# An inverse deviation from logarithm, exponential and a Newton step, an integer clip after the bf16 cast, and moved heads and value tiles, in a gated cross-attention and expert kernel

## The chip, the cores and the metric

One core of one Trainium2 chip runs the whole program. The metric is the device time of one execution in microseconds (us), here the median of three. PE is TensorE, DVE is VectorE, ACT is ScalarE, POOL is GpSimd, and SP issues most transfers.

## What is computed

A block of a gated cross-attention model: 8 batches of 512 rows of 512 channels attend to 8 contexts of 1601 rows with 16 heads, and then a routed expert network with a shared part follows. Two layer norms and three fake quantisations to int8 matter here.

```
def _layernorm(x, axis=-1, eps=1e-05):
    m = jnp.mean(x, axis=axis, keepdims=True)
    v = jnp.var(x, axis=axis, keepdims=True)
    return (x - m) / jnp.sqrt(v + eps)
...
def _qdq(x):
    s = jnp.maximum(jnp.max(jnp.abs(x), axis=-1, keepdims=True) / 127.0, 1e-08)
    return jnp.clip(jnp.round(x / s), -127.0, 127.0) * s
...
    q = _qdq(x) @ _qdq(wq).T + bq
    kv = cond @ wkv.T + bkv
    attn = jax.nn.softmax(jnp.einsum('bnhd,bmhd->bhnm', q, k) * scale, axis=-1)
    o = jnp.einsum('bhnm,bmhd->bnhd', attn, v).reshape(B, N, C)
    out = _qdq(o) @ _qdq(wp).T + bp
...
x = x + jnp.tanh(g_xattn[0]) * _L0_xattn_ref(_layernorm(x, axis=-1), ctx_2048, ...)
x = x + jnp.tanh(g_ffn[0]) * _L0_ffn_ref(_layernorm(x, axis=-1), ...)
```

## The kernel before, in words

**The main loop.** The softmax runs over 8 batches, 4 groups of 4 heads in each (`GROUPS`), and 13 steps in each group (`KT`; a step is 128 rows of the context, the last one 65). In a step PE makes 4 score tiles of 128x512 (L981) into two PSUM banks, ACT takes their exponentials (L1223), POOL adds these into an accumulator for the softmax's sum (L1778), and PE multiplies them with the value rows `v_sb` (L997).

**The work laid between.** Everything else is spread over these steps by tables of step numbers at the head of the program, as tiles that go through a ring of four PSUM banks (`r_all`, 128x512 each). In steps 3 to 11 these are the 64 maximum tiles of the group that comes next: PE makes a trial score (L894) and DVE reduces it to a row maximum (L1447). After them, at the end of step 12, stand the transpose of the row maxima (`maxT`, L899) and then the next group's queries (L873, L1429 to L1436). A value tile (`v`, L855, twelve matmuls; DVE adds the bias in L1420) is made six steps ahead of its use: six of the next batch's in group 3, the other seven in group 0, at the steps that `V_AT` lists. A group's heads (`oT`: four transposes on PE, L904, then DVE's copy and maximum, L1472 and L1475) are turned in the group that follows.

**The parts of a batch.** The x-part of batch b+1 stands in groups 1 and 2 of batch b, twelve numbered places from group 1's step 8 on: statistics, deviation (`X_STD`, ACT, a square root, L1111), its inverse and the shift (`X_RSTD`, DVE, L1354 and L1356, group 1 step 10), normalising, maxima, scale, rounding (ACT, L1124), clip (DVE, L1363, 128x512 in f32, four tiles) and the cast to bf16 integers (ACT, L1131). The o-part of batch b-1 stands in group 0 of batch b: scale (`O_SCALE`, DVE, L1391, L1303, L1305), rounding, clip, integers, their transposes (`oiT`), and the output tiles `y` (L1458 to L1463 on DVE). The h-part of batch b-1, the second layer norm, stands in steps 1 to 4 of group 1. A helper on each engine walks through these lists in program order; DVE does a step's tiles first and the part's own work after them.

**Order.** All of it is written out by hand: each engine runs its instructions in the order of the program and waits on counters. In a step with maxima the fill tiles are dealt out behind the 4 exponentials (`fill_after`). The last batch's o-part and its second layer norm lie behind the loop, in the tail, ahead of the routing of the experts.

**Sets of functions.** Exponential, square root, tanh and sigmoid are functions of ACT; the profile has an ACT_TABLE_LOAD on a line ahead of the function for which it changes the set.

Of the kernel before, what the change touches and what calls it, by code (L numbers as in the profile page):

```python
# [136 lines left out]
def fill_tiles(b, g, kt):  # L137
# [150 lines left out]
def build(nc, x, ctx_in, g_xattn, g_ffn, wq, bq, wkv, bkv, wp, bp, gate_w, gate_bias, w1, w2, w3,  # L288
# [15 lines left out]
    with ctx:  # L304
# [39 lines left out]
        std = sb("std", [P, TT], FP32)  # L344
# [154 lines left out]
        x_std_ready = sem("x_std_ready")  # L499
        h_var_ready = sem("h_var_ready")  # L500
        h_std_ready = sem("h_std_ready")
# [7 lines left out]
        x_clipped = sem("x_clipped")  # L509
        o_clipped = sem("o_clipped")  # L510
# [60 lines left out]
        def _(sp):  # L571
# [129 lines left out]
            sp.wait_ge(x_quantised, B * TT)  # L701
# [51 lines left out]
        def _(pe):  # L753
# [75 lines left out]
            def tile(key):  # L829
# [28 lines left out]
                elif kind == "xT":  # L858
                    pe.wait_ge(x_quantised, (b + 1) * TT)
# [45 lines left out]
                elif kind == "oiT":  # L905
                    pe.wait_ge(o_quantised, (b + 1) * TT)
# [190 lines left out]
        def _(act):  # L1097
            act.wait_ge(small_in, 8 * DMA)
            act.wait_ge(rounder_ready, 1)
            nc.scalar.activation(tanhs[:, :], tanhs[:, :], ACT.Tanh).then_inc(tanh_ready, 1)  # L1100
            for w, name in enumerate(("wkT", "wvT")):
# [6 lines left out]
            def deviations(ready, count, done):  # L1108
# [18 lines left out]
            def integers(src, tiles, ready, count, done):  # L1127

                for t in tiles:
                    act.wait_ge(ready, count + t + 1)  # L1130
                    nc.scalar.activation(q_int[:, t, :], src[:, t, :], ACT.Identity, bias=rounder[:, 1:2]).then_inc(done, 1)  # L1131

            def x_part(b, at):

                for half, tiles in enumerate(HALF_TILES):
# [105 lines left out]
            for b, g, kt in steps():  # L1241
# [21 lines left out]
            copy_heads(B * GROUPS - 1)  # L1263
            for key in [("hT", 0, c) for c in range(DC)] + [("logitsT", 0), ("logits", 0)]:
# [26 lines left out]
        def _(dve):  # L1291
# [67 lines left out]
            def clip_rows(src, tiles, ready, count, done):  # L1359

                for t in tiles:
                    dve.wait_ge(ready, count + t + 1)
                    V.tensor_scalar(src[:, t, :], src[:, t, :], ROUND + 127.0, ROUND - 127.0, ALU.min, ALU.max).then_inc(done, 1)  # L1363

            def x_part(b, at):
# [9 lines left out]
                elif at == X_RSTD:  # L1375
                    inverse_std(x_std_ready, b + 1, x_rstd_ready)
# [8 lines left out]
                elif at in X_CLIP:  # L1385
                    clip_rows(xin, HALF_TILES[X_CLIP.index(at)], x_rounded, b * TT, x_clipped)

            def o_part(b, at):
# [6 lines left out]
                elif at in O_CLIP:  # L1395
# [480 lines left out]
```

## Time and profile before

| | |
|---|---|
| time, median of 3 runs | 2870.08 us (2868.71 to 2871.27) |
| the profiled execution | 2870.21 us |
| its span, first to last instruction | 2868.3 us |
| granted TensorE clock, mean | 0.975 |
| busy PE, DVE, POOL, ACT | 2598.3, 2017.7, 1896.6, 1376.6 us |
| first exponential of the loop / end of the last | 123.1 / 2250.3 us |

The profiled execution's time is 1.9 us above its span, which lies outside the first and the last instruction. The loop takes three quarters of the span, and in it each engine's work is paced by steps of 3 to 9 us, so that shares over the whole span say little; the prediction reads single steps. In the rows below the first number of a timeline row is the start in the span, the second is from the start of the first to the end of the last of its instructions, and a bracket is idle time of the engine just before them with what ended it.

### The profile page before, as it was taken

Reading aid. Unit: us, or ns where it says so; the run is one execution under the profiler, and the core shown is the slowest. Engines: PE = TensorE matmul, PEld = TensorE weight load, DVE = VectorE, ACT = ScalarE, POOL = GpSimd, SP = SyncE. Lnnn points to the kernel's source line nnn. Section 1 sums busy time; section 2 is a strip of 40 time slices with the busy share of each in tenths; the row PEclk is TensorE's granted clock in tenths of the full one; section 3 lists DMA queues with packets and bytes.
Section 4 is the critical chain, followed back from the end, with each engine's and each line's share of the span. In section 5 each row is a group of like instructions: output and inputs, shape, how many; then the busy total and the mean of one; then the engine's idle time right before and its main releaser. Section 6 shows DMA issues by size and latency. Waiting matters only on the chain.

```text
span 2868.3 us, 43843 instructions
## 1 busy us (share of the span) xinstructions
PE 2598.3 (91%) x14884; PEld 1094.6 (38%) x14924; DVE 2017.7 (70%) x3990; ACT 1376.6 (48%) x2468; POOL 1896.6 (66%) x1616
## 2 busy tenths in 40 slices
PE   6798999899989999998999899989999788987887
PEld 4333433333333333333333343334332234434766
DVE  5688678867877777778777877786787866672222
ACT  4156556645664466456555655665555421110111
POOL 1287777777668677867786778777778543434556
PEclk8999999999999999999999999999999899998999
DMA  4112112211221022103111211221112123426994
GB/s 149 32 49 57 26 38 79 59 26 36 79 61 41 18 86 66 46 9 104 48 38 45 79 37 38 78 57 26 38 53 88 53 97 133 132 67 200 308 257 73
DMA packets 146479, 215.63 MB, mean 75 GB/s; under 512 B 24857, under 2 KB 78105, under 8 KB 146257
## 3 DMA queue, kind: packets, MB, share of 16 engines
q1 hardware_dynamic: 130352, 195.92, 22.8%
q0 software_dynamic: 15904, 16.91, 3.2%
q8 instruction: 120, 1.97, 0.3%
q14 instruction: 103, 0.84, 0.1%
HBM read 126.49 MB, written 34.24 MB: 56 GB/s over the span
## 4 chain that ended last, share of the span: by engine, by line
PE 54%; DVE 18%; issue 10%; POOL 6%; DMA 6%; ACT 3%; SPq 1%; POOLq 0%; DVEq 0%; ACTq 0%
DVE piece_max L1447 10%; PE r_all L855 9%; PE o_ps L997 9%; PE s_ps L981 8%; PE r_all L884 8%; PE r_all L894 6%; POOL prob_acc L1778 5%; DMA out_rows<-probs,slot_init 4%; PE r_all L944 3%; PE r_all L965 2%; PE sum_ps L1010 2%; ACT probs L1223 2%; PE r_all L1083 1%; PE sum_ps L1018 1%; PE r_all L873 1%
## 5 line engine op out<-in xcount | busy, mean ns | idle before, releaser
L1778 POOL TENSOR_TENSOR prob_acc<-prob_acc,probs 128x512 f32<-128x512 f32 x1196 | 1502.0, 1291 | 220.0 <-ACT probs L1223 219.2
L1223 ACT ACTIVATE probs<-s_ps 128x512 f32<-128x512 f32 (+1 forms) x1664 | 935.9, 596 | 678.0 <-PE s_ps L981 620.8
L1447 DVE TENSOR_REDUCE piece_max<-r_all 128x1 f32<-128x400 f32 (+1 forms) x2048 | 1026.3, 566 | 84.8 <-PE r_all L894 79.9
L894 PE MATMUL r_all<-k_flat,q_stack 96*128 96x400 f16 (+1 forms) x2048 | 582.8, 338 | 92.3 <-DVE piece_max L1447 30.9
L981 PE MATMUL s_ps<-q_stack,k_flat 97*128 97x512 f16 (+1 forms) x1664 | 611.0, 387 | 14.7 <-ACT probs L1223 12.2
L997 PE MATMUL o_ps<-probs,v_sb 128*32 128x512 f32 (+1 forms) x3328 | 447.1, 609 | 2.2 <-ACT probs L1223 1.9
L981 PEld LDWEIGHTS s_ps<-q_stack,k_flat 97*128 97x128 f16 (+1 forms) x1664 | 159.3, 99 | 536.5 <-ACT probs L1223 365.9
L1775 POOL COPY prob_acc<-probs 128x512 f32<-128x512 f32 x128 | 73.0, 615 | 410.1 <-ACT probs L1223 404.9
L894 PEld LDWEIGHTS r_all<-k_flat,q_stack 96*128 96x128 f16 x2048 | 200.3, 98 | 371.4 <-DVE piece_max L1447 159.8
L1807 POOL DMA_INDIRECT slot_rows<-payload,slot x128 | 130.2, 1017 | 191.1 <-DVE slot L1672 124.6
L1441 DVE SCALAR_TENSOR_TENSOR k_pair<-r_all,bk_col,k_pair 128x400 f16<-128x400 f32 (+1 forms) x128 | 80.8, 633 | 150.3 <-ACT k_pair L1178 149.8
L1420 DVE TENSOR_TENSOR v_sb<-r_all,pair_rows 128x512 f32<-128x512 f32 (+1 forms) x97 | 67.0, 691 | 157.2 <-PE r_all L855 157.0
L1835 POOL DMA_INDIRECT out_rows<-probs,slot_init x64 | 99.8, 1560 | 82.2 <-DMA out_rows<-probs,slot_init 44.9
L1178 ACT ACTIVATE k_pair<-r_all,bk_col 128x400 f16<-128x400 f32 (+1 forms) x128 | 76.6, 598 | 138.4 <-PE r_all L884 136.8
L1482 DVE RECIPROCAL sum_sb<-sum_ps 128x512 f32<-128x512 f32 x32 | 107.4, 3357 | 13.6 <-PE sum_ps L1018 13.6
L944 PE MATMUL r_all<-k_flat 128*128 128x512 f16 x336 | 92.1, 416 | 27.0 <-DVE sum_sb L1622 20.0
L1728 DVE TENSOR_SCALAR probs<-r_all,slot_init,tanhs 128x512 f32<-128x512 f32 x32 | 25.9, 810 | 125.5 <-DMA out_rows<-probs,slot_init 92.3
L884 PE MATMUL r_all<-ctx_hi,wkv_hi 128*128 128x400 f16 (+1 forms) x512 | 108.3, 333 | 0.0
L855 PE MATMUL r_all<-wkv_hi,ctx_hi 128*128 128x512 f16 (+1 forms) x388 | 100.4, 380 | 8.4 <-DVE ctx_lo L1413 5.3
L884 PE MATMUL r_all<-ctx_hi,wkv_lo 128*128 128x400 f16 (+1 forms) x512 | 107.8, 333 | 0.0
L884 PE MATMUL r_all<-ctx_lo,wkv_hi 128*128 128x400 f16 (+1 forms) x512 | 107.8, 333 | 0.0
L997 PEld LDWEIGHTS o_ps<-probs,v_sb 128*32 128x32 f32 (+1 forms) x3328 | 65.5, 108 | 107.6 <-issue 68.8
(268 smaller groups left out, 2981.2 us busy)
## 6 DMA issues: line engine op xcount, KB each, us to landing
k_flat<-k_pair SPq DMA_DIRECT2D x384, 100.1 KB, 2.2
ctx_raw<-in_ctx SPq DMA_DIRECT2D x96, 256.0 KB, 3.0
xin<-in_x SPq DMA_DIRECT2D x16, 1024.0 KB, 5.7
q_stack<-q_hi SPq DMA_DIRECT2D x256, 32.0 KB, 1.9
x_rows<-xin SPq DMA_DIRECT2D x8, 1024.0 KB, 4.6
h_rows<-work SPq DMA_DIRECT2D x8, 1024.0 KB, 5.0
v_sb<-x_rows SPq DMA_DIRECT2D x8, 1024.0 KB, 6.3
out_rows<-v_sb SPq DMA_DIRECT2D x8, 1024.0 KB, 5.3
```

The costliest lines, as they stand in the source:

```text
L855: last = nc.tensor.matmul(ps[0:w, :], a[:, c, t * P:t * P + w], wt[:, 1, c, :], start=(n == 0), stop=(n == 3 * DC - 1))
L884: last = nc.tensor.matmul(ps[:, 0:w], wt[:, 0, c, g * P:(g + 1) * P], a[:, c, at:at + w], start=(n == 0), stop=(n == 3 * DC - 1))
L894: last = nc.tensor.matmul(ps[:, 0:w], q_stack[0:KSPLIT, g % 2, j, qt * P:(qt + 1) * P], k_stack[0:KSPLIT, g % 2, j, at:at + w], start=True ...
L944: last = nc.tensor.matmul(ps[:, :], wt[:, c, f * P:(f + 1) * P], h[:, c, :], start=(n == 0), stop=(n == 3 * DC - 1))
L981: nc.tensor.matmul(s_ps[j % SBANKS][0:w, :], k_stack[:, g % 2, j, kt * P:kt * P + w], q_stack[:, g % 2, j, :], start=True, stop=True).then ...
L997: last = nc.tensor.matmul(o_ps[j * DH:(j + 1) * DH, :], v_sb[0:w, kt, h * DH:(h + 1) * DH], probs[0:w, slot, j, :], start=(kt == 0), stop= ...
L1223: nc.scalar.activation(probs[0:w, slot, j, :], s_ps[j % SBANKS][0:w, :], ACT.Exp).then_inc(probs_ready, 1)
L1447: V.reduce_max(piece_max[:, j * TT + qt, i:i + 1], ps[:, 0:PIECE[i]], X_AXIS).then_inc(free_of(*key), 1)
L1482: V.reciprocal(sum_sb[:, :], sum_ps[:, :]).then_inc(sums_inverted, 1)
L1778: last = G.tensor_tensor(prob_acc[:, j, :], prob_acc[:, j, :], probs[:, slot, j, :], ALU.add)
L1807: G.indirect_dma_start(out=slot_scr, out_offset=bass.IndirectOffsetOnAxis(ap=slot[:, t, k:k + 1], axis=0), in_=payload[:, t, k, :], in_off ...
L1835: G.indirect_dma_start(out=out, out_offset=bass.IndirectOffsetOnAxis(ap=e_slots[:, e, 0:1].bitcast(I32), axis=0), in_=e_y[e % 2][:, h * HA ...
```

## The change

Four things change. (1) The deviation: ACT's square root becomes a logarithm of variance plus epsilon and an exponential of -0.5 times it (a first value of 1/sqrt), and DVE's reciprocal becomes three instructions of a Newton step. The sets of functions are loaded by hand: one at the start for tanh, one that holds logarithm and exponential for the loop, and three more in the tail. (2) The clip: ACT's cast to integers follows its rounding directly, and DVE clips the bf16 integers afterwards, all four tiles in one instruction of 128x2048. Whatever waited for the integers now waits for that clip; SP's reload of the row buffer `xin` waits only for the cast. (3) Numbers of steps: the x-part's casts one place earlier and its clip at place 12 (group 2 step 5), the o-part's scale from step 3 to 4, its casts from steps 7 and 8 to 6 and 7, its clip at step 8 (before: 5 and 6), late heads from step 10 to step 12 of group 1, and value tiles 10, 11 and 12 from steps 7, 8 and 10 to 8, 10 and 11. (4) In group 0 a step's value tile now stands behind its other tiles, and on DVE behind the o-part too.

```
-V_AT = {6: 1, 7: 2, 8: 4, 9: 5, 10: 7, 11: 8, 12: 10}
+V_AT = {6: 1, 7: 2, 8: 4, 9: 5, 10: 8, 11: 10, 12: 11}
...
-X_ROUND, X_CLIP, X_INT = (9, 10), (10, 11), (11, 12)
-O_SCALE, O_ROUND, O_CLIP, O_INT, O_TURN, Y_AT = 3, (4, 5), (5, 6), (7, 8), 9, 10
-H_STD, H_RSTD, H_NORM, LATE_HEADS = 1, 2, (3, 4), 10
+X_ROUND, X_INT, X_CLIP = (9, 10), (10, 11), 12
+O_SCALE, O_ROUND, O_INT, O_CLIP, O_TURN, Y_AT = 4, (4, 5), (6, 7), 8, 9, 10
+H_STD, H_RSTD, H_NORM, LATE_HEADS = 1, 2, (3, 4), KT - 1
...
     if g == 0 and b:
-        tiles += [("v", b, t) for t in V_AT if V_AT[t] == kt]
         tiles += head_tiles(b - 1, GROUPS - 1) if kt == 2 else []
...
+        tiles += [("v", b, t) for t in V_AT if V_AT[t] == kt]
...
+            nc.scalar.preload_act_table_set("exp_and_others")
             nc.scalar.activation(tanhs[:, :], tanhs[:, :], ACT.Tanh).then_inc(tanh_ready, 1)
+            nc.scalar.preload_act_table_set("natural_log_exp_and_others")
...
                 act.wait_ge(ready, count)
-                nc.scalar.activation(std[:, :], mv[:, :, 1], ACT.Sqrt, bias=eps[:, :]).then_inc(done, 1)
+                nc.scalar.activation(log_var[:, :], mv[:, :, 1], ACT.Ln, bias=eps[:, :]).then_inc(var_logged, 1)
+                act.wait_ge(var_logged, n)
+                nc.scalar.activation(root[:, :], log_var[:, :], ACT.Exp, scale=-0.5).then_inc(done, 1)
...
                 dve.wait_ge(done, n)
-                step.mark(V.reciprocal(rstd[:, :], std[:, :]))
+                step.mark(V.scalar_tensor_tensor(out=newton[:, :], in0=mv[:, :, 1], scalar=EPS, in1=root[:, :],
+                                                 op0=ALU.add, op1=ALU.mult))
+                step.settle()
+                step.mark(V.scalar_tensor_tensor(out=newton[:, :], in0=newton[:, :], scalar=-0.5, in1=root[:, :],
+                                                 op0=ALU.mult, op1=ALU.mult))
+                step.settle()
+                step.mark(V.scalar_tensor_tensor(out=rstd[:, :], in0=newton[:, :], scalar=1.5, in1=root[:, :],
+                                                 op0=ALU.add, op1=ALU.mult))
                 step.settle()
...
-            def clip_rows(src, tiles, ready, count, done):
...
-                    V.tensor_scalar(src[:, t, :], src[:, t, :], ROUND + 127.0, ROUND - 127.0, ALU.min, ALU.max).then_inc(done, 1)
+            def clip_integers(ready, b, done):
...
+                dve.wait_ge(ready, (b + 1) * TT)
+                V.tensor_scalar(q_int[:, :, :], q_int[:, :, :], 127.0, -127.0, ALU.min, ALU.max).then_inc(done, 1)
...
-                for key in early_tiles(b, g, kt) + lead_tiles(b, g, kt) + fill_tiles(b, g, kt):
+                fill = fill_tiles(b, g, kt)
+                last = [key for key in fill if key[0] == "v"] if g == 0 and kt > 2 else []
+                for key in early_tiles(b, g, kt) + lead_tiles(b, g, kt) + fill[:len(fill) - len(last)]:
                     tile(key)
...
+                for key in last:
+                    tile(key)
...
-            for at in (O_SCALE,) + O_CLIP:
-                o_part(B - 1, at)
+            o_part(B - 1, O_SCALE)
...
             for part in routing:
                 part(0)
+            o_part(B - 1, O_CLIP)
```

How the instructions stand at three places, before and after. Names: `piece_max<-r_all` is the reduction of a maximum tile, `v_sb` a value tile's bias, `so` and `inv` the o-part's scale, `work` and `q_int` what is clipped, `o_ps` the heads' product. Line numbers behind the change differ by some 16 on DVE and 3 on PE.

The first place is DVE in steps 3 to 8 of group 0 of a batch; this is the order before:

```order
L1447 TENSOR_REDUCE piece_max<-r_all 128x1 x7
L1391 TENSOR_REDUCE amax<-head_max 128x4
L1303 TENSOR_SCALAR so<-amax 128x4
L1305 RECIPROCAL inv<-so 128x4
L1447 TENSOR_REDUCE piece_max<-r_all 128x1 x7
L1420 TENSOR_TENSOR v_sb<-r_all,pair_rows 128x512
L1447 TENSOR_REDUCE piece_max<-r_all 128x1 x7
L1420 TENSOR_TENSOR v_sb<-r_all,pair_rows 128x512
L1363 TENSOR_SCALAR work<-work 128x512 x2
L1447 TENSOR_REDUCE piece_max<-r_all 128x1 x7
L1363 TENSOR_SCALAR work<-work 128x512 x2
L1447 TENSOR_REDUCE piece_max<-r_all 128x1 x7
```

And after:

```order
L1463 TENSOR_REDUCE piece_max<-r_all 128x1 x14
L1407 TENSOR_REDUCE amax<-head_max 128x4
L1313 TENSOR_SCALAR so<-amax 128x4
L1315 RECIPROCAL inv<-so 128x4
L1436 TENSOR_TENSOR v_sb<-r_all,pair_rows 128x512
L1463 TENSOR_REDUCE piece_max<-r_all 128x1 x7
L1436 TENSOR_TENSOR v_sb<-r_all,pair_rows 128x512
L1463 TENSOR_REDUCE piece_max<-r_all 128x1 x21
L1379 TENSOR_SCALAR q_int<-q_int 128x2048
L1436 TENSOR_TENSOR v_sb<-r_all,pair_rows 128x512
```

The scale has moved behind step 4's maxima and directly ahead of a value tile, the four f32 clips between the maxima of steps 5 to 7 are gone, and one clip stands ahead of the value tile of step 8.

The second place is DVE in steps 9 to 12 of group 1, from the last statistics on. Before:

```order
L1447 TENSOR_REDUCE piece_max<-r_all 128x1 x14
L1472 COPY work<-r_all 128x4x128
L1475 TENSOR_REDUCE head_max<-work 128x4
L1354 RECIPROCAL rstd<-std 128x4
L1356 SCALAR_TENSOR_TENSOR shift<-mv,rstd 128x4
L1447 TENSOR_REDUCE piece_max<-r_all 128x1 x8
L1451 TENSOR_REDUCE row_max<-piece_max 128x16
L1379 TENSOR_REDUCE amax<-xin 128x1 x2
```

And after:

```order
L1463 TENSOR_REDUCE piece_max<-r_all 128x1 x14
L1364 SCALAR_TENSOR_TENSOR newton<-mv,root 128x4
L1367 SCALAR_TENSOR_TENSOR newton<-newton,root 128x4
L1370 SCALAR_TENSOR_TENSOR rstd<-newton,root 128x4
L1373 SCALAR_TENSOR_TENSOR shift<-mv,rstd 128x4
L1463 TENSOR_REDUCE piece_max<-r_all 128x1 x8
L1467 TENSOR_REDUCE row_max<-piece_max 128x16
L1488 COPY work<-r_all 128x4x128
L1491 TENSOR_REDUCE head_max<-work 128x4
L1395 TENSOR_REDUCE amax<-xin 128x1 x2
```

The heads have moved behind the row maximum, and ahead of the last eight maxima four small instructions with two inputs stand in place of the heads, the reciprocal and the shift.

The third place is PE at the end of the same group, step 12. Before:

```order
L981 MATMUL s_ps<-q_stack,k_flat 65x512 x2
L997 MATMUL o_ps<-probs,v_sb 32x512 x4
L981 MATMUL s_ps<-q_stack,k_flat 65x512 x2
L899 MATMUL r_all<-ident,row_max 16x128
L873 MATMUL r_all<-qT_int,wqT 128x512 x4
```

And after:

```order
L984 MATMUL s_ps<-q_stack,k_flat 65x512 x2
L902 MATMUL r_all<-ident,row_max 16x128
L1000 MATMUL o_ps<-probs,v_sb 32x512 x4
L984 MATMUL s_ps<-q_stack,k_flat 65x512 x2
L907 MATMUL r_all<-ident,oT_sb 128x128 x4
L876 MATMUL r_all<-qT_int,wqT 128x512 x4
```

The transpose of the row maxima (`row_max`) has moved ahead of the step's value products and of its last two score tiles, and the heads' transposes (`oT_sb`) stand ahead of the queries.

## Rows read from the trace of the kernel before

**Rows 1.** The profile's page: busy time, share and instructions of each engine.

```profile
PE 2598.3 (91%) x14884; PEld 1094.6 (38%) x14924; DVE 2017.7 (70%) x3990; ACT 1376.6 (48%) x2468; POOL 1896.6 (66%) x1616
```

**Rows 2.** Single steps of batch 3: window, length, then busy us of each engine.

```profile
core 0: us, PE busy (x) PEld busy (x) DVE busy (x) ACT busy (x) POOL busy (x), PEclk, DMA share, GB/s
944.73:952.76 8.03, 6.81 (x33) 2.36 (x33) 6.33 (x14) 3.79 (x6) 6.07 (x5) 1.00 0.00 0
962.80:970.89 8.09, 6.80 (x33) 2.37 (x33) 6.60 (x13) 3.61 (x7) 8.09 (x8) 1.00 0.00 0
989.09:994.99 5.90, 5.13 (x25) 1.40 (x23) 5.80 (x12) 2.29 (x4) 5.23 (x4) 1.00 0.00 0
1158.50:1164.28 5.78, 5.78 (x33) 2.32 (x31) 4.16 (x9) 2.30 (x5) 4.95 (x4) 1.00 0.00 0
1179.02:1182.49 3.47, 3.47 (x20) 1.06 (x19) 3.46 (x9) 2.30 (x5) 3.47 (x3) 1.00 0.02 5
1008.00:1014.36 6.36, 6.32 (x37) 2.70 (x35) 4.36 (x3) 5.88 (x9) 5.75 (x7) 1.00 0.21 48
1067.60:1073.92 6.32, 6.32 (x40) 3.10 (x39) 4.96 (x4) 3.26 (x7) 6.32 (x8) 1.00 0.11 27
```

**Rows 3.** Groups by line on ACT: count, busy us, mean ns, idle before.

```profile
L1111 ACT ACT_TABLE_LOAD x16 | 20.5, 1283 | 0.3
L1223 ACT ACT_TABLE_LOAD x15 | 19.2, 1283 | 3.2 <-PE s_ps L981 3.1
```

**Rows 4.** Timeline of DVE in group 0: the o-part's scale, and two f32 clips.

```profile
945.95 1.20 DVE L1303 TENSOR_SCALAR so<-amax 128x4 f32<-128x4 f32 x1
...
963.71 2.02 DVE L1363 TENSOR_SCALAR work<-work 128x512 f32<-128x512 f32 x2
```

**Rows 5.** Group 1: one line of DVE, then timelines of DVE and of POOL.

```profile
L1356 DVE SCALAR_TENSOR_TENSOR shift<-mv,rstd x16: 163/836/1012, 34.6 to 2326.5; 128x4 f32<-128x4 f32 x16
...
1018.34 1.54 DVE L1447 TENSOR_REDUCE piece_max<-r_all 128x1 f32<-128x401 f32 x3 [2.23 <-PE r_all L894]
...
1050.58 0.68 DVE L1472 COPY work<-r_all 128x512 f32<-128x512 f32 x1
...
1052.23 1.01 DVE L1356 SCALAR_TENSOR_TENSOR shift<-mv,rstd 128x4 f32<-128x4 f32 x1
1053.16 3.93 DVE L1447 TENSOR_REDUCE piece_max<-r_all 128x1 f32<-128x401 f32 x8
...
1045.80 12.33 POOL L1778 TENSOR_TENSOR prob_acc<-prob_acc,probs 128x512 f32<-128x512 f32 x10 [1.58 <-ACT probs L1223]
```

**Rows 6.** Timeline of PE: the late heads, then the end of group 1.

```profile
1049.49 0.60 PE L904 MATMUL r_all<-ident,oT_sb 128*128 128x128 f32 x4
...
1055.93 1.06 PE L997 MATMUL o_ps<-probs,v_sb 128*32 128x512 f32 x8
1057.39 0.89 PE L981 MATMUL s_ps<-q_stack,k_flat 97*65 97x512 f16 x2 [0.40 <-ACT probs L1223]
```

**Rows 7.** Group 2, the x-part's clips on DVE and casts on ACT: timelines.

```profile
1083.56 1.92 DVE L1363 TENSOR_SCALAR xin<-xin 128x512 f32<-128x512 f32 x2
...
1089.45 0.76 DVE L1363 TENSOR_SCALAR xin<-xin 128x512 f32<-128x512 f32 x2
...
1088.70 1.33 ACT L1131 ACTIVATE q_int<-xin,rounder 128x512 bf16<-128x512 f32 x2
```

**Rows 8.** The tail behind the loop: timelines of DVE, PE and ACT.

```profile
2271.03 0.43 DVE L1363 TENSOR_SCALAR work<-work 128x512 f32<-128x512 f32 x1 [5.96 <-ACT work L1124]
...
2273.49 2.49 DVE L1640 TENSOR_TENSOR k_pair<-probs,k_flat 128x512 f16<-128x512 f32 x4
...
2276.08 2.29 PE L944 MATMUL r_all<-k_flat 128*128 128x512 f16 x5 [6.99 <-issue]
...
2267.24 0.67 ACT L1197 CAST k_flat<-r_all 128x512 f16<-128x512 f32 x1
```

**Rows 9.** Timeline of DVE: a query tile's bias while POOL adds without a pause.

```profile
919.98 2.67 DVE L1432 TENSOR_SCALAR qf<-qf,bq_col 128x512 f32<-128x512 f32 x1
```

More of the change, by code:

```diff
@@ L343, in build @@
         mv = sb("mv", [P, TT, 2], FP32)
-        std = sb("std", [P, TT], FP32)
+        root = sb("root", [P, TT], FP32)
+        log_var = sb("log_var", [P, TT], FP32)
+        newton = sb("newton", [P, TT], FP32)
         rstd = sb("rstd", [P, TT], FP32)
@@ L498, in build @@
         x_var_ready = sem("x_var_ready")
-        x_std_ready = sem("x_std_ready")
+        x_root_ready = sem("x_root_ready")
+        var_logged = sem("var_logged")
         h_var_ready = sem("h_var_ready")
-        h_std_ready = sem("h_std_ready")
+        h_root_ready = sem("h_root_ready")
         x_rstd_ready = sem("x_rstd_ready")
@@ L508, in build @@
         o_rounded = sem("o_rounded")
-        x_clipped = sem("x_clipped")
-        o_clipped = sem("o_clipped")
+        x_integral = sem("x_integral")
+        o_integral = sem("o_integral")
         x_quantised = sem("x_quantised")
@@ L1106, in _, with deviations @@
             nc.scalar.copy(gateT[:, :, :].rearrange("p c e -> p (c e)"), ps[:, 0:DC * E]).then_inc(free_of("setup", "gateT"), 1)
-            def deviations(ready, count, done):
+            def deviations(n, ready, count, done):
                 act.wait_ge(ready, count)
-                nc.scalar.activation(std[:, :], mv[:, :, 1], ACT.Sqrt, bias=eps[:, :]).then_inc(done, 1)
+                nc.scalar.activation(log_var[:, :], mv[:, :, 1], ACT.Ln, bias=eps[:, :]).then_inc(var_logged, 1)
+                act.wait_ge(var_logged, n)
+                nc.scalar.activation(root[:, :], log_var[:, :], ACT.Exp, scale=-0.5).then_inc(done, 1)
             def normalised(dst, tiles, ready, count, done):
@@ L1125, in rounded, with integers @@
                                          bias=rounder[:, 0:1]).then_inc(done, 1)
-            def integers(src, tiles, ready, count, done):
+            def integers(src, tiles, rounded_already, count, done):
                 for t in tiles:
-                    act.wait_ge(ready, count + t + 1)
+                    act.wait_ge(rounded_already, count + t + 1)
                     nc.scalar.activation(q_int[:, t, :], src[:, t, :], ACT.Identity, bias=rounder[:, 1:2]).then_inc(done, 1)
@@ L1148, in o_part @@
                     if at == O_INT[half]:
-                        integers(work, tiles, o_clipped, b * TT, o_quantised)
+                        integers(work, tiles, o_rounded, b * TT, o_integral)
             def h_part(b, at):
@@ L1271, in _ @@
                     if key == ("logitsT", 1):
-                        deviations(h_var_ready, B, h_std_ready)
+                        nc.scalar.preload_act_table_set("natural_log_exp_and_others")
+                        deviations(2 * B, h_var_ready, B, h_root_ready)
+                        nc.scalar.preload_act_table_set("sigmoid_and_others")
                     if key == ("logits", 1):
@@ L1384, in x_part @@
                     dve.sem_inc(x_inv_ready, 1)
-                elif at in X_CLIP:
-                    clip_rows(xin, HALF_TILES[X_CLIP.index(at)], x_rounded, b * TT, x_clipped)
+                elif at == X_CLIP:
+                    clip_integers(x_integral, b, x_quantised)
             def o_part(b, at):
@@ L1394, in o_part @@
                     dve.sem_inc(o_inv_ready, 1)
-                elif at in O_CLIP:
-                    clip_rows(work, HALF_TILES[O_CLIP.index(at)], o_rounded, b * TT, o_clipped)
+                elif at == O_CLIP:
+                    clip_integers(o_integral, b, o_quantised)
             def h_part(b, at):
                 if at == H_RSTD:
-                    inverse_std(h_std_ready, b + 1, h_rstd_ready)
+                    inverse_std(h_root_ready, b + 1, h_rstd_ready)
             def tile(key):
```

23 lines of the change are left out of this document (11 added, 12 removed).

## The prediction

> **What bounds the kernel now.** I read the page first: PE is busy for 91% of the span, DVE 70%, POOL 66%, ACT 48% [rows 1]. So most of the loop is PE's, and a saving on ACT or DVE counts only in steps where PE waits. Next I cut the loop into steps, from one step's first exponential to the next's. Steps repeat from batch to batch within some hundredths, so batch 3 stands for all. A step with seven maxima and nothing else takes 3.47 us with PE busy throughout; one with a value tile and seven maxima takes 5.78, also PE throughout [rows 2] (its fifth and fourth step). Two steps of group 0 with the same 33 matmuls as the latter, 4 and 7, take 8.03 and 8.09, and PE idles 1.2 us in each [rows 2] (the first two steps). The timelines say why: in both, DVE holds the ring of maxima with something of the o-part. In step 4 the scale, a tiny 128x4 instruction, lasts 1.20 us; in step 7 two clips take 2.02, which elsewhere pass in 0.76 [rows 4, 7]. Near the end of group 1 DVE goes from one thing to the next without a pause, up to the row maximum [rows 5], and PE is served by it.
>
> **The tiny instructions.** L1356, two inputs of 128x4, takes 0.163 us at its shortest and 0.836 in the median [rows 5]. At 1052.23 it takes 1.01 and ends at 1053.24; POOL meanwhile adds probabilities in a row, ten in 12.33 us, one in 1.23 [rows 5], and counted from 1045.80 the sixth ends at 1053.2. So it seems to wait until the addition in flight is over. The first of the next additions has then begun already, so that a chain of such instructions, each waiting for the one before, should advance by one addition each.
>
> **The change, part by part.** All seven batches from 1 to 7 have the o-part in group 0; batches 0 to 6 have the x-part in groups 1 and 2.
>
> *Table loads.* 31 loads of 1.283 us stand on two lines [rows 3] and three more singly; five are left, so 29 x 1.283 = 37.2 us of ACT go. I put nothing of it on the path, because PE covers it: group 1's step 1 holds two loads (ACT busy 5.88) and lasts 6.36, group 2's step 1 holds none (ACT 3.26) and lasts 6.32, with PE busy 6.32 in both [rows 2] (the last two steps). The other pair of each batch lies in group 1's step 9, where DVE's string of maxima paces the step. If PE's cover went, two loads a batch would come back. At the start the load ahead of the first exponential goes (0.6 us gained), and the new clip after the first x-part costs some 0.4: nothing in sum.
>
> *Group 0.* The scale moves ahead of value tile 8, whose twelve matmuls, 2.3 us (5.78 - 3.47 [rows 2]), hide it: step 4 falls from 8.03 to the 5.78 of an undisturbed value step, -2.25. Step 7 loses the clips, 8.09 to 5.78, -2.3, and gives its value tile away (to 3.47); after the shifts 8 and 10 still have one value tile each, and step 11 gets one beside a `y`. It took 5.90 with PE busy 5.13 and DVE 5.80 [rows 2] (the third step); 2.3 us more of PE make 7.4 if its idle 0.77 is filled: the tile moves from 7 to 11 for -0.8 net. ACT's casts in steps 6 and 7 come next to a bare step, ACT 2.30 + 1.33 [rows 2, 7] against 3.47: +0.2 each at most. The new clip stands ahead of value tile 10 and hides like the scale. Sum -2.25 - 2.3 - 0.8 + 0.2 = -5.2, with the hundredths of steps 9 and 12 I take -5.3. Bounds: -6.0 if DVE's share of step 11 hides as well, -2.25 if only the scale's stall goes.
>
> *The clip.* A 128x2048 clip of bf16 is not in the trace. From below it is one 128x512 in 0.43 us [rows 8], from above four at the pitch of two in 0.76 [rows 7], 1.4 us; besides the wait for an addition of POOL, 0 to 1.25, or two, 2.4 (a bias of 128x512 took 2.67 at 919.98 while two additions ran [rows 9]). I take 0.85 plus half an addition, as the nearest rows are clips. The Trainium skill, VectorE: DVE Perf Modes, in the section on the perf-mode tier table, has 693 ns for a bf16 tensor_scalar of 2048 elements; no run here shows it yet, and with it the sum would be the same within 1.5 us.
>
> *Group 1.* The heads (1050.58 to 1052.02), the reciprocal and the shift leave DVE ahead of the last eight maxima, which begin at 1053.16 [rows 5]; four chained instructions come in. They begin at 1050.6, wait for the additions that end at 1050.75, 1052.0, 1053.2 and 1054.45, and the maxima begin at 1054.4: +1.25 (0 to 2.4 by POOL's phase; -1.8 if they didn't wait at all). At the end, PE now reaches the transpose of the row maximum where the value products stood, 1055.93, but the last maximum ends at 1057.09 [rows 5, 6] and the row maximum some 0.25 later: PE waits 1.4 us there, which swallows the 0.40 it waits now before the last scores [rows 6], +1.0. The heads' four transposes, 0.60 us [rows 6] that step 10 hid behind DVE, come in the open ahead of the queries, +0.6. Behind the transpose PE queues the value products, the last scores and the queries, and the next group's scores wait for these. The other chain, in step 2, grows by 2.5 to 3.7 us but has 2.23 us of idle DVE behind it, up to 1018.34 [rows 5], and a further pause: +0.1. Sum +2.9; range +1 to +6.5.
>
> *Group 2.* DVE loses 1.92 and 0.76 us of clips [rows 7]. But ACT's two casts (1.33 [rows 7]) move from step 4 into step 3, directly ahead of step 4's exponentials, so PE's scores give back little earlier: -0.9. The new clip comes in step 5, 0.85 + 0.6 of POOL, less 0.3 of slack: +1.1. Sum +0.2 (-0.6 to +1.8).
>
> *Tail.* DVE waits 5.96 us for ACT's roundings at 2271.03, clips, and begins on the shared experts' operands at 2273.49, for which PE waits 6.99 us until 2276.08 [rows 8]. The casts it needs were done at 2267.9 [rows 8]. Now it begins there: at most 7.0 less what the later clip costs in the routing, 0.7: -6.2 (-3 to -7). The second layer norm's chain of Newton costs 0.3 in the tail, which has no bound on DVE.
>
> **Sum.** 7 x (-5.3 + 2.9 + 0.2) - 6.2 = -21.6 us against the profiled execution's 2870.21, and so **2848.6 us**; that execution lies 0.1 us above the median of the three, so the sum holds for either. Less than 0.2%, 5.7 us, cannot be told from no change.
>
> **Rivals.**
> A. *Newton waits double* (slower). The bias of [rows 9] waited for two additions. If each of the four instructions in step 11 and the clip of group 2 do, group 1 costs 2.9 + 4 x 1.23 = 7.8 and group 2 1.4: 7 x (-5.3 + 7.8 + 1.4) - 6.2 = +21, 2891 us. For it: the row itself. Against it: all of L1356's waits end at 1.01 us or less. It decides from +6.2 us per batch in groups 1 and 2 on, where the kernel is no faster at all. Chance 0.09.
> B. *Newton waits for nothing* (the additions leave room). Each takes 0.163 [rows 5]; group 1 is +0.2: 7 x (-5.3 + 0.2 + 0.2) - 6.2 = -40, 2830 us. For it: the shortest row. Against it: the median of 0.836. Chance 0.10.
> C. *The loads were on the path.* If ACT's delay of the exponentials in steps 1 and 9 carries through, 28 x 1.283 = 36 us more come off: 2813 us. Against it: the pair of steps in [rows 2]. The Trainium skill, ScalarE: Activation LUTs, in the rules for kernel authors, says to group work by table set and to budget 2.7 us for each switch; by that 29 switches would be 78 us and the time 2771, an estimate from that page. The trace here has 1.283 for a load with 0.3 us idle in all ahead of sixteen of them [rows 3], so I keep to rows. Chance 0.04.
> D. *The stall only moves.* ACT's casts, bunched in steps 6 and 7, delay exponentials there as DVE's clips did, and only the scale's stall goes: 7 x (-2.25 + 2.9 + 0.2) - 6.2 = 0, 2870 us. For it: ACT's 3.63 in a step of 3.47. Against it: only 0.2 us of excess. Chance 0.15.
>
> **How the numbers follow.** My forecast, 2849, has 0.62; its own range is 2836 to 2862, by one microsecond a batch in group 0 or group 1 and three in the tail. B ends at 2830 and D at 2870, so 2830 to 2871 leaves out C, A and little else: some 2 in 10 with the edges. Faster by over 0.2%: 0.61 of the forecast, B, C and a little of D, 0.77. Same: most of D, 0.13. Slower: A and a little of D, 0.10.
>
> **What would show it.** Right: steps 4 and 7 of group 0 at about 5.8 and 3.5; four instructions of some 1.2 us ending with POOL's additions near the end of group 1, and PE waiting about 1.4 us at the transpose of the row maximum there; group 1's step 1 as long as before without its loads; PE's wait of 6.99 in the tail gone. Wrong: chained instructions of 0.17 or of 2.5 us; step 1 of group 1 shorter; step 11 of group 0 above 8 us, or exponentials late in steps 6 and 7.

## The result, and the profile after

The changed kernel takes 2876.48 us, the median of 20 runs (2869.97 to 2882.99); the kernel before, in the same rounds, 2868.74. The ratio is 1.0027 with a 95% interval of 1.0020 to 1.0035: slower by 0.3%, where 0.75% faster was forecast, and above the stated range of 2830 to 2871. The profiled execution took 2874.95 us, its span is 2873.0 (before: 2868.3).

The page of the changed kernel, its first lines:

```profile
span 2873.0 us, 43854 instructions
...
PE 2612.4 (91%) x14924; PEld 1103.8 (38%) x14924; DVE 2040.1 (71%) x3974; ACT 1339.7 (47%) x2455; POOL 1896.9 (66%) x1616
```

ACT is 37 us less busy, as the loads of [rows 3] said, but PE is 14 us busier than in [rows 1] with the same work. That is the first sign: PE works on the same matmuls for longer. The page's mean granted clock says the same, 0.964 after 0.975.

Where the 4.7 us of span come from, by the lengths of the steps (each from its first exponential to the next one's) summed over batches: group 0 -32.3 (75.9 instead of 80.5 us in each of seven batches), group 1 +39.5, group 2 +5.3, the tail behind the last exponential -9.0 (609.0 instead of 618.0), the start, the last batch's other groups and the rest +1.2.

Group 0 came out near its forecast. The windows of steps 4, 7 and 11 of group 0 and of step 1 of group 1 in batch 3 (columns as in [rows 2]):

```profile
952.92:959.55 6.63, 6.48 (x34) 2.53 (x34) 5.62 (x14) 3.77 (x6) 4.88 (x4) 1.00 0.00 0
970.45:973.86 3.41, 3.25 (x20) 0.95 (x12) 3.41 (x8) 3.35 (x8) 3.41 (x4) 1.00 0.00 0
991.57:999.19 7.62, 7.16 (x38) 2.90 (x36) 7.51 (x15) 2.25 (x5) 4.99 (x4) 1.00 0.00 0
1011.88:1018.20 6.32, 6.32 (x41) 2.85 (x43) 4.37 (x3) 3.65 (x8) 6.32 (x8) 1.00 0.18 49
```

PE's idle 1.2 us of steps 4 and 7 is gone, step 11 has taken the value tile, and step 1 of group 1, with two loads less, is 0.04 us shorter. Step 4 is at 6.63 us, though, where 5.78 was forecast, and step 6 has grown from 3.17 to 4.31 us. In step 6 ACT's casts now stand ahead of the next step's exponentials, which begin where the casts end, while PE had ended their first score tile at 969.2:

```profile
969.23 1.32 ACT L1138 ACTIVATE q_int<-work,rounder 128x512 bf16<-128x512 f32 x2
970.45 2.28 ACT L1230 ACTIVATE probs<-s_ps 128x512 f32<-128x512 f32 x4
```

The loss is at the end of group 1. The DVE timeline there, in batch 3:

```profile
1056.29 0.34 DVE L1364 SCALAR_TENSOR_TENSOR newton<-mv,root 128x4 f32<-128x4 f32 x1
1056.66 1.20 DVE L1367 SCALAR_TENSOR_TENSOR newton<-newton,root 128x4 f32<-128x4 f32 x1
1057.89 1.18 DVE L1370 SCALAR_TENSOR_TENSOR rstd<-newton,root 128x4 f32<-128x4 f32 x1
1059.11 1.18 DVE L1373 SCALAR_TENSOR_TENSOR shift<-mv,rstd 128x4 f32<-128x4 f32 x1
1060.22 3.93 DVE L1463 TENSOR_REDUCE piece_max<-r_all 128x1 f32<-128x401 f32 x8
```

The chain does what the prediction had it do: after a short first wait, one addition of POOL each. From the chain's start to the maxima it is 3.93 us, where heads, reciprocal and shift took 2.58 [rows 5]: +1.35, forecast +1.25. Now PE in the same stretch:

```profile
1060.84 0.82 PE L897 MATMUL r_all<-k_flat,q_stack 96*128 96x401 f16 x2 [2.74 <-DVE piece_max L1463]
...
1064.46 0.38 PE L902 MATMUL r_all<-ident,row_max 128*16 128x128 f32 x1 [1.22 <-DVE row_max L1467]
1064.77 1.94 PE L1000 MATMUL o_ps<-probs,v_sb 128*32 128x512 f32 x8
...
1069.91 1.06 PE L1000 MATMUL o_ps<-probs,v_sb 65*32 65x512 f32 x8
```

PE waits 2.74 us for the first of the last maxima and 1.22 for the row maximum. After that eight value products take 1.94 us; the same eight took 1.06 before [rows 6], and the next eight, five microseconds later, take 1.06 again. So PE itself has become slower by a factor of nearly two, and no row of DVE, ACT or POOL says so. The column PEclk of [rows 2] does, the granted clock, here in windows of one microsecond:

```profile
1059.00:1060.00 1.00, 0.00 (x0) 0.00 (x0) 0.96 (x2) 0.00 (x0) 1.00 (x2) 1.00 0.00 0
1062.00:1063.00 1.00, 0.86 (x4) 0.23 (x3) 1.00 (x3) 1.00 (x2) 0.41 (x1) 0.87 0.00 0
1063.00:1064.00 1.00, 0.24 (x1) 0.00 (x0) 1.00 (x3) 1.00 (x3) 0.85 (x1) 0.50 0.00 0
1068.00:1069.00 1.00, 1.00 (x5) 0.59 (x4) 0.34 (x1) 1.00 (x2) 0.00 (x0) 0.50 0.00 0
1069.00:1070.00 1.00, 1.00 (x7) 0.25 (x9) 0.97 (x2) 0.85 (x2) 0.00 (x0) 0.72 0.00 0
1070.00:1071.00 1.00, 1.00 (x12) 0.32 (x16) 0.96 (x3) 0.00 (x0) 0.00 (x0) 1.00 0.00 0
```

The clock falls to its lower level, 1.2 GHz instead of 2.4, at about 1062.7, some two microseconds after the first wait ended, and is back at 1069.6. From 1064.5 on PE works without a pause. The Trainium skill, TensorE: Matmul & The Clock Gate, in the part on the HAM clock gate, says that the lower clock is the state of an idle PE and that activity releases it; these rows agree, except that the fall itself came when PE was already at work again. The windows of steps 11 and 12, first before and then after:

```profile
1050.41:1056.76 6.35, 5.02 (x29) 1.15 (x27) 6.25 (x13) 3.60 (x6) 6.35 (x6) 1.00 0.00 0
1056.76:1063.87 7.11, 6.58 (x42) 2.60 (x40) 4.09 (x8) 4.89 (x10) 1.37 (x2) 1.00 0.04 9
```

```profile
1055.38:1063.82 8.44, 4.69 (x21) 1.10 (x20) 8.34 (x15) 3.70 (x8) 7.35 (x7) 0.94 0.00 0
1063.82:1074.60 10.78, 10.14 (x52) 3.96 (x53) 5.47 (x10) 4.88 (x11) 0.03 (x1) 0.73 0.00 0
```

Step 12 is 10.8 to 10.9 us in all seven batches, at a mean clock of 0.70 to 0.73. The same happens on a smaller scale in step 3 of group 2, in six of the seven batches; batch 0 and batch 3, the one without it, run the same instructions:

```profile
259.57:267.71 8.14, 7.00 (x33) 2.21 (x33) 6.52 (x13) 5.42 (x11) 5.94 (x5) 0.79 0.60 172
...
1089.67:1096.17 6.50, 5.39 (x33) 1.86 (x32) 6.40 (x13) 5.35 (x10) 5.91 (x5) 1.00 0.77 217
```

And the kernel before had it already, in step 3 of group 1, in batches 1, 2, 4 and 7 but not in 3, 5 and 6. Once, in batch 2, it had it in step 12 of group 1 too, at the very place of the loss. These rows were there to be read (step 3 in batches 1 and 3, then step 12 in batch 2):

```profile
464.68:471.78 7.10, 6.09 (x27) 1.93 (x31) 4.23 (x9) 3.69 (x6) 7.10 (x7) 0.76 0.66 152
...
1016.96:1022.74 5.78, 4.78 (x31) 1.53 (x31) 3.88 (x8) 3.66 (x6) 5.78 (x6) 1.00 0.73 164
...
781.79:789.76 7.97, 7.75 (x46) 2.84 (x40) 4.09 (x8) 4.88 (x10) 1.37 (x2) 0.84 0.04 9
```

### The profile page after: what moved, and what is told of

It reads as the page before. It is cut to its first block, busy times and chain, and to the rows that moved or that the text cites. A ratio compares the mean times of both kernels' runs of the same rounds, so it can differ in the third digit from the quotient of the medians.

```text
span 2873.0 us, 43854 instructions
## 1 busy us (share of the span) xinstructions
PE 2612.4 (91%) x14924; PEld 1103.8 (38%) x14924; DVE 2040.1 (71%) x3974; ACT 1339.7 (47%) x2455; POOL 1896.9 (66%) x1616
## 3 DMA queue, kind: packets, MB, share of 16 engines
q1 hardware_dynamic: 130352, 195.92, 22.4%
## 4 chain that ended last, share of the span: by engine, by line
PE 56%; DVE 20%; issue 9%; POOL 6%; DMA 6%; ACT 3%; SPq 1%; POOLq 0%; DVEq 0%; ACTq 0%
DVE piece_max L1463 10%; PE o_ps L1000 10%; PE r_all L887 9%; PE s_ps L984 9%; PE r_all L858 8%; PE r_all L897 6%; POOL prob_acc L1798 5%; DMA out_rows<-probs,slot_init 4%; PE r_all L947 2%; PE r_all L968 2%; PE sum_ps L1013 2%; PE r_all L1086 1%; PE r_all L876 1%; ACT probs L1230 1%; PE sum_ps L1021 1%
## 5 line engine op out<-in xcount | busy, mean ns | idle before, releaser
L984 PE MATMUL s_ps<-q_stack,k_flat 97*128 97x512 f16 (+1 forms) x1664 | 617.3, 392 | 17.4 <-ACT probs L1230 16.0
L1000 PE MATMUL o_ps<-probs,v_sb 128*32 128x512 f32 (+1 forms) x3328 | 459.8, 625 | 2.2 <-ACT probs L1230 1.9
```

What stands on the lines that cost most here:

```text
L984: nc.tensor.matmul(s_ps[j % SBANKS][0:w, :], k_stack[:, g % 2, j, kt * P:kt * P + w], q_stack[:, g % 2, j, :], start=True, stop=True).then ...
L1000: last = nc.tensor.matmul(o_ps[j * DH:(j + 1) * DH, :], v_sb[0:w, kt, h * DH:(h + 1) * DH], probs[0:w, slot, j, :], start=(kt == 0), stop= ...
```

## The experiments

Theory 1: the Newton chain waits for POOL's additions, PE runs dry, and its granted clock falls when work returns. Theory 2: the heads and the row maximum's transpose, moved within step 12, make the loss. Further rivals stand with each run. All are timed in five rounds, but for the last, which ran once; a ratio is against runs of the kernel before in the same rounds.

| run | time, us (lowest to highest) | ratio to before | steps 10+11+12 of group 1, batch 3 |
|---|---|---|---|
| before | 2868.74 (20 runs) | | 17.06 |
| changed | 2876.48 (2870.0 to 2883.0) | 1.0027 | 22.39 |
| old deviation | 2833.05 (2828.2 to 2835.7) | 0.9865 (0.985 to 0.988) | 17.09 |
| heads at step 10 | 2846.72 (2843.5 to 2850.3) | 0.9918 (0.990 to 0.993) | 20.55 |
| zeros on PE | 2854.54 (2850.0 to 2859.0) | 0.9947 (0.993 to 0.996) | 19.99 |
| chain one place later | 2829.89 (2828.6 to 2832.2) | 0.9858 (0.984 to 0.987) | 16.16 |
| new deviation alone | 2894.25 (2893.5 to 2898.1) | 1.0095 (1.008 to 1.011) | 21.15 |
| no Newton step | 2830.85 (2827.3 to 2831.3) | 0.9875 (0.986 to 0.989) | 16.35 |
| later chain, zeros | 2817.96 (2816.9 to 2823.5) | 0.9835 (0.982 to 0.985) | 16.16 |
| before, zeros | 2868.52 (2864.4 to 2873.0) | 0.9998 (0.999 to 1.001) | 17.05 |
| POOL off the chain | 2840.84 (2835.0 to 2850.2) | 0.9901 (0.989 to 0.992) | 19.46 |
| value tiles back | 2877.81 (one run) | | 22.46 |

**The old deviation in the changed kernel.** The edit (the names of ACT and DVE as in the kernel before; the loads by hand go too):

```
-                nc.scalar.activation(log_var[:, :], mv[:, :, 1], ACT.Ln, bias=eps[:, :]).then_inc(var_logged, 1)
-                act.wait_ge(var_logged, n)
-                nc.scalar.activation(root[:, :], log_var[:, :], ACT.Exp, scale=-0.5).then_inc(done, 1)
+                nc.scalar.activation(std[:, :], mv[:, :, 1], ACT.Sqrt, bias=eps[:, :]).then_inc(done, 1)
...
+                step.mark(V.reciprocal(rstd[:, :], std[:, :]))
```

> Only the deviation is put back (square root, reciprocal, one shift; 29 more table loads); clip, step numbers and value tiles stay as changed. Theory 1 (the Newton chain waits for POOL four times in a row, PE runs dry in steps 11 and 12 of group 1, and its granted clock falls): steps 11 and 12 together fall from 19.2-19.7 us to about 14.5 at full clock, seven times 5 us, so about 2841 us. Theory 2 (the heads and the transpose moved within step 12 make the loss): the two steps stay above 18 us and the time above 2870. If the loads lay on the path, they would add some 36 us to either.

Measured: 2833 us, and full clock in all three windows of steps 10 to 12:

```profile
1034.52:1037.68 3.16, 3.16 (x20) 0.95 (x17) 2.56 (x7) 2.22 (x4) 3.16 (x4) 1.00 0.00 0
1037.68:1043.23 5.55, 4.36 (x21) 1.10 (x20) 5.52 (x13) 3.70 (x8) 5.55 (x5) 1.00 0.00 0
1043.23:1051.61 8.38, 7.70 (x51) 3.25 (x53) 5.47 (x10) 4.78 (x11) 2.57 (x3) 1.00 0.00 0
```

Theory 2 falls: with the moved heads but without the chain the three steps take 17.09 us, as long as before. The rest of the change is worth some 36 us; the new deviation takes 43 back.

**The heads back at step 10.** `-LATE_HEADS = KT - 1`, `+LATE_HEADS = 10`.

> Only the late heads go back from step 12 to step 10 of group 1; everything else stays as changed. Theory 1 (chain and clock): DVE has the heads' 1.4 us and the chain's 3.9 us in one stretch again, PE's dry stretch stays, so steps 10 to 12 stay within 1 us of 22.4 and the time within 8 us of 2876. Theory 2 (moved heads): steps 11 and 12 lose some 3 us, seven times, so about 2855 us.

Measured: 2847 us, 20.6 to 21.1 us for the three steps. Both expectations miss. DVE's stretch ahead of the last maxima is longer than in the changed kernel, as theory 1 had it, but the lower clock now falls on less work:

```profile
1040.20:1043.80 3.60, 3.60 (x25) 1.61 (x23) 3.32 (x8) 2.30 (x5) 3.21 (x4) 1.00 0.00 0
1043.80:1053.36 9.56, 5.47 (x25) 1.33 (x27) 9.39 (x15) 3.59 (x6) 6.93 (x6) 0.86 0.00 0
1053.36:1060.75 7.39, 7.30 (x47) 2.62 (x41) 3.77 (x8) 4.88 (x11) 0.04 (x1) 0.95 0.04 9
```

From the means, the clock is at half for 2 x (0.14 x 9.56 + 0.05 x 7.39) = 3.4 us here, and for 2 x (0.06 x 8.44 + 0.27 x 10.78) = 6.8 in the changed kernel; PE works for all of the 3.4 us, and for 5.6 of the 6.8. So a longer stretch on DVE need not cost more clock: the price is half of the work that PE does at the lower clock, 1.7 us here and 2.8 there. Why the clock came back sooner, no run shows. Steps 10 to 12 give 13 of the 30 us over seven batches. Another 10 are that step 3 of group 2 has 6.5 us in all batches in this run's profile.

**Zeros on PE while it waits.** The changed kernel with matmuls that add zeros to the heads' accumulator:

```
+KEPT = {(11, 2): 12, (12, 1): 5}
...
+            def kept_busy(g, n):
+                for _ in range(n):
+                    nc.tensor.matmul(o_ps[0:DH, :], still[0:KSPLIT + 1, :], q_stack[:, g % 2, 0, :], start=False, stop=False)
```

> The changed kernel, with matmuls of zeros added into the heads' accumulator where PE waits in group 1: twelve in step 11 behind the third score tile and five in step 12 ahead of the transpose of the row maximum, about 0.21 us each, 3.6 us in waits of 4.0. Theory 1, the part on the clock: the granted clock stays at its upper level, step 12 falls from 10.8 to about 8.0 us and step 11 stays at 8.2 to 8.4, about 20 us less, 2856. Rival (the waits alone are the loss, the clock is a by-product of PE having nothing to do): the steps stay as they are and the time is 2876 or a little more.

Measured: 2854.5 us, 22 less than the changed kernel, by giving PE more to do. The windows of steps 11 and 12:

```profile
1044.39:1052.84 8.45, 7.97 (x37) 2.58 (x37) 8.35 (x15) 3.70 (x8) 7.36 (x7) 1.00 0.00 0
1052.84:1061.21 8.37, 8.10 (x52) 3.24 (x52) 5.46 (x10) 4.77 (x10) 0.04 (x1) 1.00 0.01 2
```

Step 11 keeps its 8.45 us, since DVE's chain is unchanged; step 12 falls from 10.8 to 8.4 at full clock. This separates the two prices: the chain's waits cost 19.99 - 17.06 = 2.9 us a batch, and the clock 22.4 to 22.9 less 20.0, some 2.6.

**The chain one place later.** `X_RSTD` from 4 to 5, `X_NORM` to (6, 7), `X_AMAX` to {7: (0, 1), 8: (2, 3)}: the same Newton step, behind the row maximum.

> The Newton chain of the x-part stands one place later, behind the row maximum, where POOL has ended the group's additions; normalising and maxima follow one place later each, the scale stays. Theory 1: PE gets its last maxima without a pause, the clock stays up, steps 11 and 12 fall to about 15 us together, seven times 4.5, about 2845 us. Theory 2 (moved heads): no more than 1 us a batch is gained, 2869 or more.

Measured: 2830 us; steps 11 and 12 take 3.95 and 9.04, less than either expectation. Step 0 of group 2 grows by 1.0 us and step 1 shrinks by as much. The chain's first two instructions still meet POOL there (1.04 and 1.20 us in batch 3, the other two 0.16), but all maxima stand ahead of it now.

**The new deviation alone**, in the kernel before.

> The kernel before with only the new deviation: logarithm, exponential, Newton chain and table loads by hand; clips, step numbers and value tiles as before. Theory 1 (chain starves PE, clock falls): steps 10 to 12 of group 1 go from 17.1 to the 20.6-21.1 us of the run with the heads at step 10, seven times 3.8, less some 3 us for loads, so about 2893 us. Rival (the loss needs the moved heads): within 6 us of 2870. Rival (loads on the path): 36 us less than either.

Measured: 2894 us, as theory 1 had it; steps 10 to 12 take 20.5 to 21.3 in the batches. Alone it costs 26 us.

**The Newton step left out**, in the changed kernel: `scale=0.5` in the exponential, and `V.reciprocal(rstd, root)` in place of three instructions. The refinement is missing.

> The changed kernel without the Newton step: ACT takes exponential of plus half the logarithm, and DVE takes the old reciprocal and shift; table sets, clip, step numbers and value tiles stay as changed. It leaves the refinement of the inverse deviation out. Theory 1: the same steps 11 and 12 as with the square root (13.9 us together), and the 29 loads are worth only what they cost at step 2 of group 1 (0.2 a batch) and at the loop's start (3.5), about 2827 us. Rival (loads on the path): below 2805 us.

Measured: 2831 us. The old deviation, with 29 loads more, has 2833, and the two ranges overlap. Step by step the loads cost more than these 2 us. Steps 1 and 2 of group 1 take 8.74 us here and 8.96 there, steps 10 to 12 take 16.35 and 17.09, and the loop starts 2.7 us earlier here. In steps 11 and 12 the difference comes from one small instruction of step 11 that waits for POOL, first with the loads and then without:

```profile
1038.79 0.91 DVE L1356 SCALAR_TENSOR_TENSOR shift<-mv,rstd 128x4 f32<-128x4 f32 x1
...
1036.64 0.16 DVE L1365 SCALAR_TENSOR_TENSOR shift<-mv,rstd 128x4 f32<-128x4 f32 x1
```

The two loads of step 9 delay the exponentials that POOL adds, and its additions end 0.7 us later, counted from the start of step 10. An estimate from these steps is 7 x (0.22 + 0.74) + 2.7 = 9 us for the 29 loads; in this profile three batches at the lower clock in step 3 of group 2 (8.1 us, none there) take 5 of them back. So most of the 37 us of loads were hidden, and the Trainium skill's budget for a switch of sets that the prediction cites, 78 us for all of them, is not seen in the time.

**Zeros at the other pauses**, in the kernel with the later chain: `KEPT = {(1, 3, 0): 4, (2, 3, 0): 2, (2, 3, 1): 2}` by group, step and score tile, and ahead of a score tile `{(1, 3, 0): 2, (2, 4, 0): 4}`.

> The kernel with the chain behind the row maximum, plus matmuls of zeros where PE waits at step 3 of group 1 (six), step 3 of group 2 (four) and ahead of step 4 of group 2 (four), 0.21 us each, within the pauses there. If those pauses let the clock fall in some batches and not in others: step 3 of group 1 is 5.9 us and step 3 of group 2 6.5 us in all batches, at full clock, some 14 us less than without them, about 2816. Rival (the long ones are long for another reason, a late transfer): both lengths stay, 2830 or some us more.

Measured: 2818 us. Step 3 of group 1 is 5.86 us in all batches from 1 on and step 3 of group 2 is 6.5 in all, where the later chain alone had 7.5 in six and 8.1 in three batches. This is the fastest version, 1.65% below the kernel before and the same arithmetic as the changed one.

**The same zeros in the kernel before**, at step 3 of group 1 alone.

> The kernel before, with six matmuls of zeros where PE waits at step 3 of group 1. In the profile of before, four of seven batches have 7.1 to 7.5 us there at a mean clock of 0.76, three have 5.78 at full clock. If the pause is what lets the clock fall: 5.8 to 6.0 in all batches, about 6 us less, 2864. Rival (a late transfer): unchanged or slower, 2870 to 2876.

Measured: no change, 0.9998 (0.999 to 1.001). But the clock is held: in this run's profile the step is at full clock in all batches, where the kernel before has 0.76 to 0.77 in four, and step 12 of batch 2 is too. The step has 5.8 to 6.2 us in five of the seven batches and still 7.0 and 6.9 in batches 5 and 7, since PE waits there for a transfer, behind the zeros. The window of batch 5 and PE's wait in it:

```profile
1561.16:1568.18 7.02, 5.64 (x35) 1.72 (x33) 3.89 (x8) 3.67 (x7) 7.02 (x7) 1.00 0.65 150
...
1563.39 0.34 PE L896 MATMUL r_all<-k_flat,q_stack 96*128 96x401 f16 x1 [1.38 <-DMA k_flat<-k_pair]
```

So both are at work in this step: the pause lowers the clock, and in some batches the transfer lands late (in the kernel before once, in batch 2, where PE waits 1.90 us for it and 1.1 in the other batches). Whether the zeros have to do with the late transfers, no run shows. The last exponential ends 5 us earlier and the tail is 3 us longer in this profile, and the time does not move.

**POOL off the chain.** In group 1 PE sums the probabilities of steps 10 and 11, and POOL those of step 8:

```
+    if n % GROUPS == 1:
+        return (4, 10, 11, KT - 1)
```

> The changed kernel, but in group 1 of every batch PE instead of POOL sums the probabilities of steps 10 and 11 (POOL gets step 8 back), so that POOL has little to add while the Newton chain runs. If the chain waits for POOL's additions: its last three instructions take 0.16-0.2 us each instead of 1.2, PE gets its maxima 2.5 us or more earlier, the clock stays up, and steps 10 to 12 go from 22.4 to about 17.7 us (0.6 for the sums on PE), seven times 4.5: about 2845 us. Rival (the chain is slow in itself, by its waits on its own results): 1.2 us each as before, and 2876 us or some more.

Measured: 2841 us. DVE's chain in batch 3, and POOL's last additions ahead of it:

```profile
1039.06 1.38 DVE L1367 SCALAR_TENSOR_TENSOR newton<-mv,root 128x4 f32<-128x4 f32 x1
1040.47 0.16 DVE L1370 SCALAR_TENSOR_TENSOR newton<-newton,root 128x4 f32<-128x4 f32 x1
1040.67 0.16 DVE L1373 SCALAR_TENSOR_TENSOR rstd<-newton,root 128x4 f32<-128x4 f32 x1
1040.87 0.16 DVE L1376 SCALAR_TENSOR_TENSOR shift<-mv,rstd 128x4 f32<-128x4 f32 x1
```

```profile
1035.46 4.95 POOL L1801 TENSOR_TENSOR prob_acc<-prob_acc,probs 128x512 f32<-128x512 f32 x4
```

The first instruction waits for the addition that ends at 1040.41; with none behind it, the other three take 0.16 us. So the 1.2 us were POOL's. The Trainium skill, SBUF — State Buffer, in Who interferes with whom, says that a DVE instruction with two SBUF inputs and a GpSimd instruction that reads SBUF block each other for a whole instruction; both traces agree for DVE's side. The three steps take 19.46 and not 17.7, since the first wait alone is 1.4 and PE has the sums; step 9 is 1.1 us shorter in return.

**The value tiles back** at steps 7, 8 and 10, in a single run:

> The changed kernel with value tiles 10, 11 and 12 back at steps 7, 8 and 10 of group 0 (still behind the step's other tiles). By the prediction's term for that move, -0.8 us: step 7 from 3.4 to about 5.8 us, step 11 from 7.6 to about 5.9, group 0 longer by some 0.7 us than the 75.9 of the changed kernel. Rival (most of group 0's gain is the moved tiles): group 0 back towards 80.

Measured: 2877.8 us, group 0 at 75.8 us: step 7 takes 5.23, step 8 5.77, step 11 4.90 and step 12 9.28, where the changed kernel has 3.41, 5.29, 7.62 and 8.97. In the steps of this profile the move is worth nothing.

## Why the prediction was wrong

The term that failed is "Sum +2.9; range +1 to +6.5" for group 1, and in part "Sum +0.2" for group 2. Both were worked out at full clock, and the prediction had no term, rival or bound for a clock that changes. What hid it is the sentence that steps repeat from batch to batch within some hundredths, so that batch 3 stands for all: in step 3 of group 1 they did not (5.78 to 7.49 us), and batch 3 was one of those at full clock.

- **Group 1, forecast +2.9.** The mechanism and its price at full clock were right: with zeros on PE the three steps cost 2.9 us more than before, the chain advances by one addition each, and PE waits 1.22 us at the transpose (forecast 1.4). But the waits, 2.74 us ahead of the last maxima and then 1.22, were priced by their length alone. They brought PE to the lower clock just ahead of the work of step 12. Measured: 38 us over seven batches in steps 10 to 12, of which 7 x 2.9 are waits and some 18 are clock. That is 5.5 us a batch, inside the stated +1 to +6.5; but that range was made for waits, and the range around the sum allowed group 1 only one microsecond a batch. The moved heads cost nothing by themselves (17.09 against 17.06 with the old deviation): step 12 is 1.3 us longer and steps 10 and 11 are 1.2 shorter, much as the forecast's terms had it, which took the heads off DVE's stretch and put +1.0 and +0.6 at the end.
- **Group 2, forecast +0.2.** 67.6 us in batch 3 at full clock, against 68.2: -0.6, the lower bound. In the other six batches the clock falls in step 3 and costs 1.6 each. The new clip, shortest, median and longest of 16 in ns:

```profile
L1379 DVE TENSOR_SCALAR q_int<-q_int x16: 684/1186/1322, 48.4 to 2294.5; 128x2048 bf16<-128x2048 bf16 x16
```

The shortest is the one at the start, where POOL doesn't add; there the 693 ns of the Trainium skill, VectorE: DVE Perf Modes, the perf-mode tier table, agree with the trace. In the loop it takes nearly twice that.

- **Group 0, forecast -5.3.** -4.6, and the sum is nearer than its terms, by luck. The clips' stall went in full, but step 4 fell by 1.4 us and not 2.25, step 6 grew by 1.1 where 0.2 at most was allowed, and the value tiles' move was to give -0.8 and gave nothing, by the last experiment. Steps 2, 3, 5, 8 and 12 fell by 1.4 together, for which there was no term but some hundredths.
- **Table loads, forecast nothing.** Nearly: 2 us between the medians of the two runs that differ in them, 2833 and 2831, and some 9 by their steps, of 37 us of loads. The cover by PE in step 1 of group 1 was read rightly (0.04 us); what was missed is that the loads of step 9 delay POOL, and with it the small instruction that waits for POOL.
- **Tail, forecast -6.2.** -9.0. The shared experts' matmuls (`k_flat`) now start 19.0 us behind the last exponential, before 25.8, so 6.8. The first eight are also faster, at full clock now and at a mean of 0.53 before. First before, then after:

```profile
2276.08 3.50 PE L944 MATMUL r_all<-k_flat 128*128 128x512 f16 x8 [6.99 <-issue]
```

```profile
2283.07 1.89 PE L947 MATMUL r_all<-k_flat 128*128 128x512 f16 x8
```

Here the clock gave 1.6 us back, which the forecast did not have either.
- **The rivals.** A came nearest in sign and is refuted in its mechanism: every chained instruction waited once at most, none twice. B falls with the 1.2 us of each link. C is refuted by the two runs that differ in the loads. D happened in part: exponentials are late in step 6, which the prediction names as a sign of being wrong, but by 1.1 us a batch, and the clips' stall did go.

Put together without the clock's loss in the loop: 7 x (-4.6 + 2.9 - 0.6) - 9.0 + 1.2 = -24, 2846 us against the 2848.6 of the forecast. The clock, 18 in group 1 and 6 x 1.6 in group 2, is +28: 2874, and the profiled execution has 2874.95.

What stays open: why step 3 of group 2 kept its clock in batch 3, and in every batch of some kernels, with the same instructions and the same waits of PE ahead of it and in it (0.60, 0.6 and 0.26 us in every batch, within 0.03). This clock probably makes part of the wider spread of the changed kernel (13 us over 20 runs, where the kernel before has 7 but for one outlier of 6373 us): its fastest run, 2869.97 us, has a mean clock of 0.967 and its slowest, 2882.99, has 0.962. Which steps make this difference is not shown.

## What to carry to other kernels

Price a wait of PE twice: for its own length, and for the work behind it at half the clock; read the granted clock of every step and every batch beside its length, since a step that is long in some batches and short in others with the same instructions already shows the danger. A chain of tiny two-input DVE instructions beside a POOL that adds without pause costs one addition per link, so it belongs where PE waits for nothing behind it, and moving it by one place turned a loss of 0.3% into a gain of 1.4%. Test a suspected clock loss by adding harmless matmuls in the wait: if more work makes the kernel faster, it was the clock.

## What the runs showed of the hardware that was not expected

Matmuls of zeros held the granted clock at its upper level: 17 of them a batch, twelve in 2.76 us and five in 1.25, saved 22 us. A clock once lowered stayed low for 5 us of unbroken work, 1064.5 to 1069.6 in the rows above. And the same code took 6.50 or 8.14 us in a step from one batch to the next, so that a difference of 10 us between two kernels' medians can come from how many batches fall on either side.
